# A perceiver layer on one core: self-attention scores by row halves for pairs of heads, and a rearranged first turn of the cross-attention

## The edit

In the self-attention two heads are scored as a pair, each on its own 64 rows of the array. `qz` with its zeros is gone; `qT` holds the turned queries as they come, written by one ScalarE copy of 128 rows (before: a ScalarE and a VectorE copy of 64 rows each). The two heads of a pair write to two banks; for each query or key tile the product of the one head is followed by that of the other, and the same for the product with the selector, which is now `[P, PAIRS, P]`, with the maxima of even heads in rows 0 to 63 and of odd heads in rows 64 to 127. A pair starts once both banks are free. The feed-forward's lines are the same in both kernels.

```diff
+    def rows(self, s):
+        return slice(self.ROWS * s, self.ROWS * (s + 1))
+
-    def score(self, pe, b, n, t, g):
+    def score(self, pe, b, g):
...
-        wait(pe, self.max_done, self.ROUNDS * b + n - 1)
-        for s in range(2):
-            last = self.nc.tensor.matmul(self.psS[n % 2][:, s * SQ:(s + 1) * SQ], self.qz[:, 2 * g + s, t * P:(t + 1) * P],
-                                         self.kT[:, g, :], start=True, stop=True)
-        last.then_inc(self.smax_done, 1)
+        wait(pe, self.max_done, self.HEADS * b + 2 * g)
+        for t in range(self.NQ):
+            for s in range(2):
+                last = self.nc.tensor.matmul(self.psS[s][:, t * SQ:(t + 1) * SQ], self.qT[self.rows(s), g, t * P:(t + 1) * P],
+                                             self.kT[self.rows(s), g, :], start=True, stop=True)
+                if t == self.NQ - 1:
+                    last.then_inc(self.smax_done, 1)
...
-                        wait(pe, exp_done, HEADS * b + h - 1)
+                        wait(pe, exp_done, HEADS * b + k)
                         for t in range(NQ):
-                            ps = psE[h % 2][:, t * SQ:(t + 1) * SQ]
-                            nc.tensor.matmul(ps, prep.kT[:, h // 2, t * P:(t + 1) * P], prep.qz[:, h, :], start=True, stop=False)
-                            last = nc.tensor.matmul(ps, sel[:, h, :], prep.mT[:, h // (HEADS // 2), :], start=False, stop=True)
-                        last.then_inc(st_done, 1)
+                            for s in range(2):
+                                nc.tensor.matmul(psE[s][:, t * SQ:(t + 1) * SQ], prep.kT[prep.rows(s), g, t * P:(t + 1) * P],
+                                                 prep.qT[prep.rows(s), g, :], start=True, stop=False)
+                            for s in range(2):
+                                last = nc.tensor.matmul(psE[s][:, t * SQ:(t + 1) * SQ], prep.sel[prep.rows(s), g, :],
+                                                        prep.mT[prep.rows(s), k // (HEADS // 2), :], start=False, stop=True)
+                                if t == NQ - 1:
+                                    last.then_inc(st_done, 1)
```

In the first turns of the cross-attention:

```diff
# SyncE: load of the projection weights and the bias one block later
-                        if j == B:
+                        if j == B + 1:
# ScalarE: their hi part two blocks later, and the bias columns
-                        if j == B:
+                        if j == B + 2:
                             act.wait_ge(w_in, 16)
                             nc.scalar.activation(w_hi[:], w_raw[:], ACT.Copy).then_inc(whi_done, 1)
                             nc.scalar.activation(prep.identr[:], ident[:], ACT.Copy).then_inc(prep.identr_done, 1)
+                            act.wait_ge(bias_in, 16)
+                            nc.scalar.activation(bias_cols[:], bias[:].rearrange("p (c a) -> p c a", a=1).to_broadcast([P, DC, P]),
+                                                 ACT.Copy).then_inc(bias_cols_done, 1)
# VectorE: the lo part in turn 1, the bias columns no longer
-                    if first and j == B + 1:
+                    if isinstance(i, int) and i == 1 and j == 3:
                         dve.wait_ge(whi_done, 1)
                         nc.vector.tensor_tensor(w_lo[:], w_raw[:], w_hi[:].bitcast(F32), ALU.subtract).then_inc(wlo_done, 1)
-                        dve.wait_ge(bias_in, 16)
-                        nc.vector.tensor_copy(bias_cols[:], ...).then_inc(bias_cols_done, 1)
# ScalarE and VectorE at the end of turn 0: key block 0 before the queries
                 if more:
-                    split_queries(i + 1)
-                    split_keys(i + 1, 0)
+                    (turn 0: split_keys(i + 1, 0), then split_queries(i + 1); later turns as before)
                     split_keys(i + 1, 1)
# GpSimd
-            nc.gpsimd.memset(prep.qz[:].bitcast(F32), 0.0).then_inc(prep.zeros_done, 1)
-            nc.gpsimd.memset(prep.mz[:].bitcast(F32), 0.0)...   (now ahead of the key blocks of turn 0)
# TensorE, scores(b, j): the wait for the lo part of the keys stands at the first product that reads it
-                pe.wait_ge(klo_done, blocks(b, j))
+                pe.wait_ge(khi_done, blocks(b, j))
...
+                            if q == 0 and k is keysT_lo:
+                                if c == 0:
+                                    pe.wait_ge(klo_done, blocks(b, j))
```

More of the change, by code:

```diff
@@ L120, in __init__ @@
         self.ROWS = 4 * DH
-        self.ROUNDS = self.NQ * self.PAIRS
+        self.ROUNDS = self.HEADS
         DC, SQ, NQ = self.DC, self.SQ, self.NQ
         self.ln = Layernorm(nc, X, sb, sem)
-        self.pick = sb("pick", [P, HEADS])
+        self.pick = sb("pick", [P, self.PAIRS])
+        self.sel = sb("sel", [P, self.PAIRS, P], F32R)
         self.w_hi = sb("w_hi", [P, DC, 3 * D], F32R)
@@ L133, in __init__ @@
         self.k4 = sb("k4", [P, NQ, HEADS, 4, DH], F32R)
-        self.qz = sb("qz", [P, HEADS, SQ], F32R)
+        self.qT = sb("qT", [P, self.PAIRS, SQ], F32R)
         self.kT = sb("kT", [P, self.PAIRS, SQ], F32R)
@@ L156, in __init__ @@
         self.kT_done = sem("kT_done")
-        self.qz_done = sem("qz_done")
-        self.qz1_done = sem("qz1_done")
+        self.qT_done = sem("qT_done")
+        self.sel_done = sem("sel_done")
         self.smax_done = sem("smax_done")
@@ L192, in qk_lo_parts, with copy_keys @@
                                          ALU.subtract).then_inc(self.qklo_done, 1)
-    def copy_keys_and_queries(self, dve, b, u):
+    def copy_keys(self, dve, b, u):
         dve.wait_ge(self.turned, self.PAIRS * b + 2 * u + 1)
@@ L197, in copy_keys_and_queries @@
                                    ).then_inc(self.kT_done, 1)
[L198 to L212, removed]
+    def maximum(self, dve, b, h):
+        dve.wait_ge(self.smax_done, self.HEADS * b + h + 1)
+        self.nc.vector.tensor_reduce(self.negmax[:, :, h], self.psS[h % 2][:].rearrange("p (t k) -> p t k", t=self.NQ),
                                      AX.X, ALU.max, negate=True).then_inc(self.max_done, 1)
+    def maxima_columns(self, half, first):
+        PAIRS = self.PAIRS
+        own = slice(first + half * PAIRS // 2, first + (half + 1) * PAIRS // 2)
+        return self.mz[:, half, :, :].rearrange("p t (s n) -> p t s n", s=2)[:, :, :, own]
@@ L215, in split_maxima @@
     def split_maxima(self, dve, b, half):
-        HEADS, ROUNDS = self.HEADS, self.ROUNDS
+        HEADS, PAIRS = self.HEADS, self.PAIRS
         own = slice(half * HEADS // 2, (half + 1) * HEADS // 2)
-        low = slice(HEADS + half * HEADS // 2, HEADS + (half + 1) * HEADS // 2)
-        dve.wait_ge(self.max_done, ROUNDS * b + (half + 1) * ROUNDS // 2)
+        dve.wait_ge(self.max_done, HEADS * b + (half + 1) * HEADS // 2)
         if isinstance(b, int) and b == 0:
-            dve.wait_ge(self.zeros_done, 2)
+            dve.wait_ge(self.zeros_done, 1)
@@ L223, in split_maxima @@
         wait(dve, self.m_turned, 2 * b + half - 1)
-        self.nc.vector.tensor_copy(self.mz[:, half, :, own], self.negmax[:, :, own]).then_inc(self.mhi_done, 1)
+        source = self.negmax[:, :, own].rearrange("p t (g s) -> p t s g", s=2)
+        self.nc.vector.tensor_copy(self.maxima_columns(half, 0), source).then_inc(self.mhi_done, 1)
         dve.wait_ge(self.mhi_done, 2 * b + half + 1)
-        self.nc.vector.tensor_tensor(self.mz[:, half, :, low], self.negmax[:, :, own],
-                                     self.mz[:, half, :, own].bitcast(F32), ALU.subtract).then_inc(self.mlo_done, 1)
+        self.nc.vector.tensor_tensor(self.maxima_columns(half, PAIRS), source,
+                                     self.maxima_columns(half, 0).bitcast(F32), ALU.subtract).then_inc(self.mlo_done, 1)
@@ L242, in qk_hi_parts, with copy_queries @@
                                       ACT.Copy).then_inc(self.qkhi_done, 1)
-    def copy_other_queries(self, act, b, u):
+    def copy_queries(self, act, b, u):
         act.wait_ge(self.turned, self.PAIRS * b + 2 * u + 2)
-        if isinstance(b, int) and b == 0 and u == 0:
-            act.wait_ge(self.zeros_done, 2)
-        self.copy_queries(self.nc.scalar.activation, u, 0, ACT.Copy).then_inc(self.qz_done, 1)
+        self.nc.scalar.activation(self.qT[:, 2 * u:2 * u + 2, :], self.psT[1][:].rearrange("p (g q) -> p g q", g=2),
+                                  ACT.Copy).then_inc(self.qT_done, 1)
     def save_values(self, act, b):
@@ L588, in turn @@
                 if more:
-                    split_queries(i + 1)
-                    split_keys(i + 1, 0)
+                    if weighing:
+                        split_queries(i + 1)
+                        split_keys(i + 1, 0)
+                    else:
+                        split_keys(i + 1, 0)
+                        split_queries(i + 1)
                     split_keys(i + 1, 1)
@@ L743, in turn @@
                 if more:
-                    split_queries(i + 1)
-                    split_keys(i + 1, 0)
```

(50 more changed lines are left out.)

32 lines of the change are left out of this document (8 added, 24 removed).

## The computation

```python
# cross-attention (on layernorm(x))
scores = jnp.einsum('bqd,bkd->bqk', q1, key) / 0.72
attn = jax.nn.softmax(scores, axis=-1) * drop_mask
o = jnp.einsum('bqk,bkd->bqd', attn, value) + bias
x = x + jnp.einsum('bqd,de->bqe', o, weights)
# self-attention (on layernorm(x)): m = 16 heads, d = 16, n = 256
q, k, v = (einsum('bnc,hc->bnh', x, W).reshape(b, n, m, d) for W in (Wq, Wk, Wv))
weight = softmax(einsum('bimd,bjmd->bmij', q * d ** -0.25, k * d ** -0.25), axis=-1)
a = einsum('bmij,bjmd->bimd', weight, v).reshape(b, n, m * d)
x = x + einsum('bnh,ch->bnc', a, Wout) + bout
# feed-forward (on layernorm(x)): silu(x Wup + bup) * (x Wgate + bgate) * routing scores, then Wdown
```

## Where the time went without the edit

| | us |
|---|---|
| median of three runs | 755.0 |
| profiled execution, its own time | 753.67 |
| span of the profile | 751.5 |
| PE busy (x3742) | 667.6 (89%) |
| PEld busy | 561.6 (75%) |
| DVE busy (x824) | 536.7 (71%) |
| ACT busy (x685) | 407.4 (54%) |
| POOL busy (x275) | 429.2 (57%) |

### Its profile

One profiled execution on the slowest core, in us unless ns is written; L12 is line 12 of the kernel. 1 busy time (PEld: TensorE's weight loads), 2 busy tenths in 40 slices (PEclk: granted clock), 3 DMA queues, 4 the chain that ended last, 5 costly groups with the idle time before them and its releaser, 6 DMA issues. The chain is left out here.

```text
span 751.5 us, 11940 instructions
## 1 busy us (share of the span) xinstructions
PE 667.6 (89%) x3742; PEld 561.6 (75%) x3742; DVE 536.7 (71%) x824; ACT 407.4 (54%) x685; POOL 429.2 (57%) x275
## 2 busy tenths in 40 slices
PE   5759999999968976988888869999979999999997
PEld 3549989989957975888887757777747677677776
DVE  4863685675574868787878537999977935688865
ACT  3255766666663735867777636444424443444452
POOL 2438769949942505655657616676646776533431
PEclk9978999999996998999999999999989999999999
DMA  5656647747731600000000021111111126466632
GB/s 171 209 183 232 236 181 257 259 175 253 246 103 51 228 26 21 1 1 3 0 0 1 1 67 43 48 50 42 42 42 29 42 59 207 140 209 221 227 111 70
DMA packets 33463, 84.28 MB, mean 112 GB/s; under 512 B 5136, under 2 KB 12880, under 8 KB 33424
## 3 DMA queue, kind: packets, MB, share of 16 engines
q1 hardware_dynamic: 33424, 83.78, 33.5%
HBM read 82.46 MB, written 1.31 MB: 111 GB/s over the span
## 5 line engine op out<-in xcount | busy, mean ns | idle before, releaser
L775 POOL TENSOR_TENSOR xa_probs<-xa_probs,xa_mask 128x512 f32<-128x512 f32 x64 | 90.1, 1427 | 58.1 <-ACT xa_probs L532 51.2
L1481 POOL TENSOR_TENSOR ff_G<-ff_G,ff_gate 128x1024 f32 (+1 forms) x32 | 82.8, 2586 | 67.0 <-ACT ff_gate L1613 67.0
L1174 POOL TENSOR_TENSOR sa_p_lo<-sa_probs,sa_p_hi 128x512 fp32r<-128x512 f32 x64 | 82.0, 1284 | 52.2 <-ACT sa_p_hi L1204 48.1
L635 DVE TENSOR_TENSOR xa_pT_lo<-xa_psP,xa_pT_hi 128x512 fp32r<-128x512 f32 x64 | 41.2, 686 | 54.3 <-ACT xa_pT_hi L540 54.2
L780 POOL TENSOR_TENSOR xa_vals_lo<-xa_vals_raw,xa_vals_hi 128x1024 fp32r<-128x1024 f32 x24 | 60.5, 2521 | 12.8 <-ACT xa_vals_hi L522 12.8
L2049 POOL TENSOR_TENSOR ff_d_lo<-ff_d_raw,ff_d_hi 128x256 fp32r<-128x256 f32 x32 | 35.0, 1095 | 57.3 <-ACT ff_d_hi L2030 57.3
L1608 ACT ACTIVATE ff_G<-ff_psU,ff_bup 128x1024 f32 (+1 forms) x32 | 35.7, 1116 | 56.4 <-PE ff_psU L1687 56.4
L1613 ACT ACTIVATE ff_gate<-ff_psG,ff_bgate 128x1024 f32<-128x1024 f32 x32 | 35.7, 1116 | 50.7 <-PE ff_psG L1687 50.6
L540 ACT ACTIVATE xa_pT_hi<-xa_psP 128x512 fp32r<-128x512 f32 x64 | 34.6, 593 | 51.5 <-PE xa_psP L828 51.5
L1994 DVE TENSOR_TENSOR ff_h_lo<-ff_G,ff_h_hi 128x1024 fp32r<-128x1024 f32 x32 | 43.1, 1345 | 23.0 <-ACT ff_h_hi L2033 21.5
L1646 POOL TENSOR_TENSOR ff_w_lo<-ff_w_raw,ff_w_hi 128x512 fp32r<-128x512 f32 x32 | 51.5, 1610 | 11.4 <-ACT ff_w_hi L1604 11.4
(11 more groups left out here) (292 smaller groups left out, 1893.2 us busy)
## 6 DMA issues: line engine op xcount, KB each, us to landing
xa_keysT_raw<-in_ctxT SPq DMA_DIRECT2D x32, 512.0 KB, 3.4
xa_mask<-in_mask SPq DMA_DIRECT2D x32, 512.0 KB, 4.2
xa_vals_raw<-in_ctx_ SPq DMA_DIRECT2D x32, 512.0 KB, 3.6
ff_scores<-fs_scratch SPq DMA_DIRECT2D x64, 256.0 KB, 3.3
ff_w_raw<-in_up_gate SPq DMA_DIRECT2D x32, 256.0 KB, 2.6
ff_d_raw<-in_down SPq DMA_DIRECT2D x32, 128.0 KB, 2.9
X<-in_x SPq DMA_DIRECT2D x4, 256.0 KB, 4.3
out<-X SPq DMA_DIRECT2D x8, 128.0 KB, 1.8
```

The lines of the kernel that those rows point to most:

```text
L775: nc.gpsimd.tensor_tensor(probs[:, j % 2, q, :], probs[:, j % 2, q, :], mask[:, j % 2, q, :], ALU.mult).then_inc(masked, 1)
L1174: nc.gpsimd.tensor_tensor(p_lo[:, r], probs[:, r], p_hi[:, r].bitcast(F32), ALU.subtract).then_inc(plo_done, 1)
L1481: return nc.gpsimd.tensor_tensor(row(c), row(c), gate[:, s], ALU.mult)
```

## Expected

TensorE was taken to bound steady self-attention narrowly (busy 49.87 of 55 us), and VectorE's order of work turn 0. Terms of 6, 1.5 and 10 us gave 17.5 us off 755.0, so 737 us, range 725 to 749.

## Timing with the edit

The edit saved 0.59% of the run time.

The changed kernel took 749.84 us (median of 16 runs, 740.19 to 756.41) against 753.86 us for the kernel before on the same chips (16 runs, 748.45 to 760.79). The ratio is 0.9941, with a 95% interval of 0.9915 to 0.9967: 4.4 us faster (0.0059 x 753.86), where 17.5 us were forecast. In a later comparison of the same two kernels it was 0.9942 (0.9895 to 0.9989). The profiled execution of the changed kernel was a long one, 751.56 us, so a second trace of each kernel was taken, from executions of 743.30 us (changed) and 751.82 us (before).

The account below looks back on a forecast made before the run.

Parts of the forecast that it names:

- the pairs: Self-attention: if two row halves run together, 176 steps of 0.12 us go, 21 us; half counted, 10 us.
- its rival: Halves no faster, some 60 groups of paired products each stall 0.25 us: 15 us added, 762 us; chance of slower 0.04.
- The discount: Self-attention pairs: half counted, 10 us, as a pair waits for both banks and TensorE leads VectorE's chains by about 5 us.
- The first turn: Cross-attention turn 0: bias copy and work beside it leave VectorE, closing TensorE's 5.20 us gap and the lower clock; 6 us.
- The selector: Start of self-attention: the 1.45 us selector copy the first scores wait for is done earlier by GpSimd; 1.5 us.
- The feed-forward: Feed-forward stage: should keep its time; no term in the sum.

Follow-up runs that it names:

- the rearranged turn alone: The kernel before with only the first-turn part of the change; self-attention kept full height, with `qz` and its own selector copy. Median 751.13 us against 753.16, no ratio.

## Afterwards

### Why the prediction was wrong

Forecast were 17.5 us off, 737 us with 725 to 749 as the range; measured were 4.4 us (749.84 us against 753.86). The direction was right and the size was not.

**Main cause: the pairs, the step "176 steps of 0.12 us go, 21 us", of which 10 were to reach the end.** The steps went, and changes of height took their place. The half-height products do run two at a time, one pair each 0.12 us. But a stretch of them between full-height products costs up to 0.39 us: TensorE takes 207 ns instead of 117 to the first product of the other height, and 0.105 us of its weight load is exposed, on the way in and on the way out. There are 49 stretches in the self-attention, against 180 steps saved, 21.1 us. TensorE was busy there for 127.4 and 129.2 us in two traces before and for 123.7 and 123.4 us in two after. With the time at the lower clock level counted as half (an estimate), it is 123.5 us against 116.6: 6.9 us saved, so the changes of height took some 14 of the 21 us. The stage took 152.4 and 152.9 us before, 151.3 and 150.6 after; and from its first transposes of x on, where the earlier selector no longer counts, 144.0 and 144.5 before, 144.6 and 143.9 after: nothing. That changes of height cost TensorE this time was shown by adding them: one more full-height product inside each of the 32 groups lengthened the stage by 15.9 us, and the same product in a full-height version by 2.3 us. A part of this distance is the granted clock, 0.91 against 0.98; TensorE's busy time, corrected in the same way, grew by 13.8 and by 4.3 us, 0.30 us for each group. The prediction cited the drain at a change of mode and left it without a price; its rival set 0.25 us for each of some 60 groups, near the 49 stretches and their 0.29 us in the mean, but without the parallel run of the halves.

**What was left of the saving met a lower clock and other waits.** The sum had no term for the clock in this stage. From the first transposes of x on, TensorE's saving at the upper level is 6.6 us; 3.3 us of it went because 12.3 us of its busy time and not 5.7 were at the lower level, and 3.4 us went into idle time. At least 11 us of this busy time were at the lower level in all five traces with half-height products, and at most 8.5 us in the five without; why is open.

**The discount was put on the wrong thing.** Half of the 21 us was taken off because a pair waits for both banks and TensorE has little lead over VectorE. With the pair's order and wait on full-height products of the second computation the stage was 1.1 us longer than without, so that wait is not what took the 10 us. VectorE's 16.4 us less busy time brought nothing that can be told apart: the waits for its copies of the queries (5.4 us from the first transposes on) went, and those for its maxima grew from 2.7 to 8.3 us. Whether the maxima's own wait for both banks does that was not tried. TensorE was the bound, as the prediction said, in so far as work added to it alone lengthened the stage by most of its size (15.9 us of 20.5); work taken from it did not shorten the stage.

**The first turn: forecast 6 us, measured 6.0 and 6.5.** The turn ends at 39.4 and 39.2 us instead of 45.5 and 45.7, and alone, without the pairs, at 39.5. The wait of 5.20 us fell to 1.65 and the low clock after it is gone. The size was right, and so was the wait; why it was so long was only half seen. The forecast took the 3.39 us of the bias copy as the copy's own. With the pairs alone (the first-turn part undone) the copy stayed on VectorE, and took 0.28 us, because the zeros that GpSimd wrote to `qz` beside it (3.51 us) were gone; turn 0 ended at 41.65 us. With the rearranged turn alone the zeros were still written, and another pair of VectorE instructions beside them took 2.23 us instead of 0.73, without making the turn longer. So either part of the change shortens turn 0 by itself, the rearranged turn by 6.0 us and the pairs by 3.9 us, and together they bring no more than 6.0 to 6.5. The 4.1 us by which the pairs alone were faster are matched by this turn and not by the self-attention.

**The selector: forecast 1.5 us, measured 1.7.** From the start of the self-attention to its first transposes of x it took 8.4 us before and 6.7 after, in both traces each.

**The feed-forward: forecast unchanged, measured 3 us longer.** No term stood for it in the sum. It took 314.9 and 314.4 us in the two traces before, and 317.2 to 319.4 us in the eight traces of the seven other kernels, with the first turn alone as well as with the pairs alone. It is the granted clock: 0.98 in both traces before and 0.95 or 0.96 in the eight others, where TensorE was busy for 298.0 to 300.1 us with the same 1230 products, against 294.0 and 294.1. Part of it stands at the start of the down projection: the same eight products of 64x512 took 3.67 us before and 5.85 us after. The windows around them in the kernel before and in the changed kernel's second trace (busy PE, PEld, DVE, ACT, POOL, clock):

```profile
647.00:657.00 10.00, 8.69 (x30) 5.65 (x31) 7.24 (x4) 5.00 (x7) 6.72 (x4) 1.00 0.41 133
```

```profile
635.00:645.00 10.00, 8.54 (x16) 4.16 (x16) 7.01 (x4) 3.73 (x5) 5.55 (x3) 0.66 0.38 129
```

In both TensorE had stood idle for 1.46 us just before; in one the clock stayed at its upper level (2.4 GHz), in the other it went to the lower (1.2 GHz). In the eight traces of the other kernels these products took 5.58 to 7.08 us, in six of them after the same idle time. Why the clock stays up in the kernel before alone is open: neither the instructions nor the idle time there differ.

**A collision in turn 2, in one of two traces, took 7.4 us.** The changed kernel's first trace, VectorE, GpSimd and the TensorE row that waited:

```profile
110.27 1.30 POOL L795 TENSOR_TENSOR X<-X,xa_bias_w 128x512 f32<-128x512 f32 x1
...
111.22 8.72 DVE L633 TENSOR_TENSOR split_lo<-xa_keysT_raw,split_hi 128x1024 fp32r<-128x1024 f32 x1
111.54 2.54 POOL L781 TENSOR_TENSOR xa_probs<-xa_probs,xa_mask 128x512 f32<-128x512 f32 x2
...
114.04 2.36 POOL L786 TENSOR_TENSOR xa_vals_lo<-xa_vals_raw,xa_vals_hi 128x1024 fp32r<-128x1024 f32 x1
...
116.37 2.48 POOL L781 TENSOR_TENSOR xa_probs<-xa_probs,xa_mask 128x512 f32<-128x512 f32 x2
...
118.82 3.35 POOL L786 TENSOR_TENSOR xa_vals_lo<-xa_vals_raw,xa_vals_hi 128x1024 fp32r<-128x1024 f32 x1
...
120.69 1.19 PE L855 MATMUL xa_psS<-split_hi,pr_x_hi 128*128 128x512 f32 x2 [4.65 <-DVE xa_S L656]
```

A subtraction that takes 1.2 to 2.4 us elsewhere took 8.72, and ended when GpSimd's seventh instruction without a gap was under way. TensorE stood for 4.65 us and then ran at the lower clock (0.50 from 120 to 124 us). In the second trace the turn was not disturbed, and in that pair of traces the whole gain is 8.5 us. How often the collision falls in the runs that were only timed is not known; it is one part, of unknown size, of the distance between those 8.5 us and the 4.4 us of the medians.

### What to carry to other kernels

Half-height products run in pairs, but price the way in and out before counting their steps: here 0.39 us for a stretch between full-height products, against 0.117 us saved for each pair, so four products in a stretch lose and twelve in a row gain. By this count, half-height work of different origin is better put side by side, and short groups left at full height; neither was tried here. And when a stage is bound by one engine, price each change of that engine's mode as a term of the sum of its own; a general discount for waits hides the term that decides. And look at what runs beside a slow instruction before you move it: the 3.39 us copy was a copy of 0.28 us beside a GpSimd fill of 3.51 us.

### What the runs showed of the hardware

A change between full-height and half-height products (of 256 columns each) costs TensorE up to 0.39 us for the way in and out, at the full granted clock: 207 ns instead of 117 to the next product, and then 0.22 us instead of 0.117, each twice.

Two heads on different row halves ran together even when all four products of the one stood ahead of the other's in the kernel: eight products took four steps, as when issued in turn, and the second product in the trace, of the other head by all appearance and so the fifth in the kernel, started 13 ns after the first.

VectorE's subtraction of two float32 operands took 1.2 to 2.4 us as a rule, but 8.72 us once and 12.07 us once in another kernel, beside GpSimd instructions that followed each other without a gap. The Trainium skill, page SBUF — State Buffer, section SBUF: two separate sides, says that the two engines share a pair of ports that one holds alone for a whole instruction. The trace agrees in that one engine was held up by the other, and shows that this can last through most of six instructions and not only one. VectorE's copy of the bias columns took 3.39 us beside a GpSimd fill of 3.51 us and 0.28 us without it.

The granted clock after the same idle time of 1.46 us, in the same code, was at the upper level in the two traces of one kernel and fell to the lower in six traces of others (in the remaining two the idle time was 1.75 and 2.57 us, and it fell too). A change in one stage can go with a lower clock in another that it doesn't touch, here hundreds of us later.
